# Moving GpSimd weight sums and the first output additions between the first two token groups of a fused macaron block

### Which function is being tuned?

```python
def ternary_quant(w):
    scale = jnp.mean(jnp.abs(w)) + EPS
    q = jnp.clip(jnp.round(w / scale), -1.0, 1.0) * scale
    return w + jax.lax.stop_gradient(q - w)

def _L0_ffn_ref(x, W_up, W_gate, W_down):        # 512 -> 2048 -> 512
    wu, wg, wd = ternary_quant(W_up), ternary_quant(W_gate), ternary_quant(W_down)
    hidden = jax.nn.silu(jnp.einsum('bsd,ed->bse', x, wu)) * jnp.einsum('bsd,ed->bse', x, wg)
    return jnp.einsum('bse,de->bsd', hidden, wd)

x = L0_attn_u
x = x + 0.5 * _L0_ffn_ref(_layernorm(x), W_up, W_gate, W_down)
x = x + _L0_attn_ref(_layernorm(x), ...)         # Mamba, not touched by the change
x = x + 0.5 * _L0_ffn_ref(_layernorm(x), W_up, W_gate, W_down)
```

### Which lines change?

Four edits, all in the first feed-forward part. GpSimd does 11 of its 16 `s_sum` pieces within the direct group instead of 13, at other places, and the other five once the rows of group 2 are written. The first eight `t_sums` pieces are no longer made in the direct group; all sixteen are made in group 1, behind `low_parts` instead of ahead of it, 3, 3, 3, 3 and 4 pieces in the first five block pairs, where before there were 2, 1, 1, 1, 1, 1, 1. The wait for VectorE's `sum_step` ahead of them is gone. VectorE computes the output scale and makes its first addition (`add_tile(0)`) after all four `stats` of group 2 and its variance, instead of the scale ahead of `rows_low(1, 0)` and the addition after two `stats`. TensorE's wait for all sixteen `s_sum` pieces stands ahead of `p7` of block pair 4 instead of behind `p3` of pair 3.

```diff
-                                for i in {0: (0, 1), 1: (2, 3), 2: (4,), 3: (5, 6), 4: (7, 8), 5: (9, 10), 6: (11, 12)}.get(p, ()):
+                                for i in {1: (0, 1, 2), 2: (3,), 3: (4, 5), 4: (6, 7), 5: (8, 9), 6: (10,)}.get(p, ()):
                                     s_sum(i)
-
-                            pool.wait_ge(rl_done, after(2))
-                            t_sums(0, 3)
                             inv_std(2)
-                            pool.wait_ge(rl_done, after(3))
-                            t_sums(3, 5)
+
                             pool.wait_ge(rl_done, after(4))
-                            for i in range(13, 16):
+                            for i in range(11, 16):
                                 s_sum(i)
-                            t_sums(5, 8)
...
                         def seven(g, ln, between=()):
                             for p in range(HK):
-                                for i in between[p:p + 1]:
-
-                                    pool.wait_ge(sum_step, after(4 * (HK * g + p) + 4))
-                                    t_sums(*i)
                                 low_parts(g, p, 0, sums[p % 2])
                                 low_parts(g, p, 1, sums[p % 2])
                                 if p == 5 and ln is not None:
                                     inv_std(ln)
+                                for i in between[p:p + 1]:
+                                    t_sums(*i)
...
-                            seven(1, 3, ((8, 10), (10, 11), (11, 12), (12, 13), (13, 14), (14, 15), (15, 16)))
+                            seven(1, 3, ((0, 3), (3, 6), (6, 9), (9, 12), (12, 16)))
...
-                            out_scales()
                             rows_low(1, 0)
                             rows_start(1, 1)
                             rows_sums(1, 1)
                             rows_low(1, 1)
-                            for c in range(2):
-                                stats(2, c)
-                            add_tile(0)
-                            for c in range(2, CH):
+                            for c in range(CH):
                                 stats(2, c)
                             dve.wait_ge(stat_done, after(3 * CH))
                             dve.wait_ge(rl_done, after(2))
                             variance(2)
+                            out_scales()
+                            add_tile(0)
                             add_tile(1)
...
+                                if first and p == HK // 2:
+                                    pe.wait_ge(s_done, 16)
                                 p7(g, p)
                                 p3(g, p)
-                                if first and p == HK // 2 - 1:
-                                    pe.wait_ge(s_done, 16)
```

### Where does the old version spend its time?

One profiled execution on the slowest core, in us unless ns is written; L12 is line 12 of the kernel. 1 busy time (PEld: TensorE's weight loads), 2 busy tenths in 40 slices (PEclk: granted clock), 3 DMA queues, 4 the chain that ended last, 5 costly groups with the idle time before them and its releaser, 6 DMA issues. The chain is left out here.

```text
span 1795.0 us, 35730 instructions
## 1 busy us (share of the span) xinstructions
PE 1749.3 (97%) x13262; PEld 1287.3 (72%) x13262; DVE 1340.4 (75%) x2316; ACT 943.1 (53%) x1419; POOL 823.2 (46%) x565
## 2 busy tenths in 40 slices
PE   6999999999999989999999999999999999999998
PEld 3578888888888844444444444555888888888887
DVE  7978777787775748778777777557887777877665
ACT  7745647456474455435445535434557465474553
POOL 2856336254262426456456455636244362352533
PEclk9999999999999999999999999999999999999999
DMA  7032120211313031112112111111121311112100
GB/s 328 24 89 43 47 69 29 78 41 47 88 27 115 0 103 33 56 38 65 56 35 67 56 35 45 54 65 42 48 43 47 88 41 47 41 47 65 41 24 24
DMA packets 136028, 104.49 MB, mean 58 GB/s; under 512 B 103952, under 2 KB 103952, under 8 KB 134160
## 3 DMA queue, kind: packets, MB, share of 16 engines
q1 hardware_dynamic: 135952, 103.60, 19.1%
HBM read 49.59 MB, written 25.17 MB: 42 GB/s over the span
## 5 line engine op out<-in xcount | busy, mean ns | idle before, releaser
L474 POOL TENSOR_TENSOR f_hlo<-f_h,f_hhi 128x768 f16<-128x768 f32 x135 | 201.5, 1493 | 604.9 <-ACT f_hhi L651 576.0
L1225 PE MATMUL f_gate_ps<-spare 128*128 128x256 f16 x2688 | 329.7, 272 | 1.2 <-ACT f_gate_ps L719 1.2
L1149 PE MATMUL f_down_ps<-wd,f_hhi 128*128 128x256 fp8e4 x1440 | 318.5, 273 | 0.7 <-DVE xa L846 0.6
L1149 PE MATMUL f_down_ps<-wd,f_hlo 128*128 128x256 fp8e4 x1440 | 318.5, 273 | 0.0
L1225 PEld LDWEIGHTS f_gate_ps<-spare 128*128 128x128 fp8e4 x2688 | 254.8, 97 | 45.9 <-issue 2.2
L1225 PE MATMUL f_up_ps<-spare,wu 128*128 128x256 f16 x1792 | 229.9, 273 | 0.1
L1225 PEld LDWEIGHTS f_up_ps<-spare,wu 128*128 128x128 fp8e4 x1792 | 172.9, 98 | 23.0 <-issue 0.3
L846 DVE SCALAR_TENSOR_TENSOR xa<-f_down_ps,out_scale,xa 128x512 f32<-128x512 f32 x195 | 136.3, 742 | 59.5 <-PE f_down_ps L1149 59.2
L1597 POOL TENSOR_TENSOR s_am<-s_tri,s_al 128x512 f16<-128x512 f16 x128 | 153.1, 1225 | 6.1 <-DVE s_al L1857 6.1
L1149 PEld LDWEIGHTS f_down_ps<-wd,f_hhi 128*128 128x128 f16 x1440 | 140.9, 98 | 18.0 <-issue 1.8
L1149 PEld LDWEIGHTS f_down_ps<-wd,f_hlo 128*128 128x128 f16 x1440 | 140.9, 98 | 16.3
(11 more groups left out here) (230 smaller groups left out, 3298.9 us busy)
## 6 DMA issues: line engine op xcount, KB each, us to landing
res<-xa SPq DMA_DIRECT2D x16, 1024.0 KB, 4.3
xa<-res SPq DMA_DIRECT2D x16, 1024.0 KB, 5.3
xa<-in_u SPq DMA_DIRECT2D x8, 1024.0 KB, 5.2
xa<-res SPq DMA_DIRECT2D x32, 256.0 KB, 2.6
res<-xa SPq DMA_DIRECT2D x32, 256.0 KB, 2.0
spare<-in_w_up SPq DMA_DIRECT2D x4, 1024.0 KB, 10.5
late<-in_w_gate SPq DMA_DIRECT2D x4, 1024.0 KB, 18.1
late<-in_w_in SPq DMA_DIRECT2D x1, 2320.0 KB, 8.2
```

The lines of the kernel that those rows point to most:

```text
L474: last = nc.gpsimd.tensor_tensor(hlo[:, p, a:b, :], src, hhi[:, p, a:b, :], ALU.subtract)
L1149: last = nc.tensor.matmul(at, part[:, p, kind, m * P:(m + 1) * P], wd[:, weight, p, :], start=(p == 0 and part is hhi and (m == 0 or name ...
L1225: last = nc.tensor.matmul(acc[:, j * HT:(j + 1) * HT], w[:, k, e * P:(e + 1) * P], xop[part][:, o, k, :, :], start=(fresh and (j, k, part) ...
```

### How fast was the old version?

| | |
|---|---|
| median of three runs | 1798.07 us (1796.78 to 1799.7) |
| the profiled execution's own time | 1796.78 us |
| its span in the trace | 1795.0 us |
| PE (TensorE matmul) busy | 1749.3 us (97%) |
| DVE (VectorE) busy | 1340.4 us (75%) |
| ACT (ScalarE) busy | 943.1 us (53%) |
| POOL (GpSimd) busy | 823.2 us (46%) |
| mean granted TensorE clock | 0.995 |

### Faster or slower?

New time over old: 1.0055, so slower.

The kernel took 1808.32 us (1806.77 to 1808.89) against 1798.07 us before, each the median of five runs: ratio 1.0055, 95% interval 1.0044 to 1.0067. It became 10 us slower. The profiled execution took 1808.26 us, with a span of 1806.5 us, 11.5 us longer than before.

The account below looks back on a forecast made before the run. The prediction took TensorE to bound the kernel nearly everywhere, so that only its waits count. It summed 1798.1 + 2.5 (last silu, less the head start) + 2 (pair sums) to about 1802.5 us and predicted 1802.3 us, range 1797.8 to 1807.5.

Parts of the forecast that it names:

- The first step: End of the direct group: TensorE's wait for GpSimd's low parts goes, so TensorE restarts some 0.4 to 1 us sooner.
- The second step: Group 1: GpSimd's 7.0 us a pair against TensorE's 6.3 us holds up the last silu, 2.5 us lost after the head start.
- The third step: Group 1: VectorE's pair sums wait for a GpSimd that no longer pauses, 0 to 5 us lost, 2 us likeliest.

### Why was the prediction wrong?

**The main cause.** The change puts eight more of GpSimd's weight sums into group 1, whose block pairs have no room for them: they hold up VectorE's pair sums, or GpSimd's own low parts, and in the end TensorE. In the traces group 1 took 58.0 us before and 72.7 us after. With the weight sums alone moved the kernel took 1810.8 us against 1797.0 us; with all other edits and the weight sums back out of the way it took 1794.6 us against 1796.9 us. Of the 14.7 us, about 10.8 us come with the amount: the same sixteen pieces ahead of the low parts, as the old order had them, still made group 1 69.7 us long, where eight fewer made it 59.0 us. Another 3.0 us come with the order: the old amount behind the low parts gave 61.0 us. The remaining 0.9 us come with the change's other edits.

**How it reaches TensorE.** The prediction said that TensorE bounds the kernel, and that only its waits count. That held, but for what the clock does behind a wait. GpSimd's back-to-back pieces meet VectorE's pair sums, four steps that read two operands in SBUF and take 0.41 to 0.43 us each undisturbed. In the changed kernel each took 1.27 to 1.74 us in pair 1, about as long as the GpSimd instruction beside it, and GpSimd's three pieces took 3.56 us instead of 3.20 us. The sum into PSUM (line 933 of the changed kernel) stands behind the pair sums in VectorE's queue, and TensorE waits for that sum: 3.5, 3.6 and 3.0 us, in pairs 2, 4 and 6. The Trainium skill states this in "SBUF — State Buffer", section "Who interferes with whom": a `tensor_tensor` of VectorE with both inputs in SBUF contends with GpSimd's reads, through a port pair that the two engines share and that is an exclusive lock. The trace agrees: steps of 1.3 us beside pieces of 1.2 us, and 0.42 us where GpSimd is idle. By the same section an instruction with at most one SBUF input, outside the modes in which VectorE uses two ports, does not contend; the trace agrees here as well, as the product into `f_h` with one operand in PSUM (line 951 there) took 0.75 us at 121.7 us, with GpSimd busy, and 0.75 us at 169.2 us, with GpSimd idle.

**The first step, a head start of 0.4 to 1 us from the direct group: the right way, too small.** It was 3.4 us. The wait for the low parts went (1.2 us), as predicted, and the wait for the first addition fell from 2.3 to 1.3 us; but TensorE had entered the down product 0.7 us later than before (78.06 against 77.41 us, a start that lay between 77.4 and 78.3 us in the eight traces), and all told it restarted behind the addition 1.8 us sooner, at 93.47 instead of 95.23 us. Two things made this more than was forecast. The move that had lasted 6.14 us lasted 1.04 us, so VectorE came to its stats 4.4 us sooner (88.87 instead of 93.24 us). And the output scale, counted as new work ahead of the addition, had stood ahead of it before as well, from 84.10 us. The other 1.6 us were not in the sum at all: before, the matmuls behind the 2.3 us wait ran at half the clock for some 3.4 us (the granted clock was 0.51 from 95.2 to 98.6 us), and behind the 1.3 us wait they did not.

**The second step, 2.5 us because GpSimd's low parts hold up the last silu: it did not come in this form.** In the changed kernel ScalarE's silu waits for TensorE and not for GpSimd. The step is true of another kernel: with the pieces ahead of the low parts, the silus waited 14.8 us for GpSimd, and TensorE took 8.3 us a pair instead of 6.3 us. Even there the count of GpSimd's busy time (7.0 us a pair) was too small by 1.3 us, which is about the time for which GpSimd has to wait for the next pair sums.

**The third step, 0 to 5 us and most likely 2 us for pair sums that wait for GpSimd: this is the step that failed, by its size.** The mechanism was named, from a single move that had lasted 6.14 us, but its price was an estimate without a working. All four steps waited, each for another GpSimd instruction, 3.8 us more in two of the pairs and 3.3 us in a third, and TensorE had only 0.3 us of slack against it. That made waits of 10.1 us, where group 1 had 1.2 us before. The other part of the term was missing: behind the first of these waits the granted clock was 0.50 (1.2 GHz) for 5 us, and over the three stretches of 18.8, 17.2 and 15.3 us that follow the waits it averaged 0.85, 0.90 and 0.89. Worked out as lost share times length, that is 2.8 + 1.7 + 1.7 = 6.2 us, an estimate; the waits (8.9 us more) and the clock come to 15.1 us together, beside the 14.7 us measured. In the sum, group 1 stood with 5.3 us of loss (2 us, and 3.3 us for the silu) and lost 14.7 us; the direct group stood with 0.8 us of gain and gained 3.4 us. The 9.4 us missed in the first, less 2.6 us in the second, are within 0.1 us the difference between the 4.5 us of the sum (1802.6 us; the forecast stood at 1802.3 us) and the 11.4 us of the two traces. The time came out 0.8 us above the upper end of the range, 1807.5 us.

**What stays open.** Why two pieces in each of eight pairs cost as much as 3, 3, 3, 3, 4 (1807.4 us against 1808.3 us) is seen but not predicted: four waits of 2.8 us instead of three of 3.0 to 3.6 us. Its executions lay in two places, near 1801.8 us and near 1807.5 us. In the one that was profiled, of the second kind, the matmuls behind the first two waits took 7.1 and 7.0 us where the same work took 5.3 us undisturbed, so the lower clock cost about 3.5 us; whether the faster executions were spared this is not known, as none has a trace. And the order was changed only together with the wait for VectorE's pair sums that stood ahead of the pieces: how the 3.0 us divide between the two was not tested.

### What carries over to other kernels?

Work moved to an engine with idle time is free only if its dependence loop has room: here GpSimd was busy 4.9 us of each 6.3 us pair, but the 1.5 us of idle time was needed, since the next pair sums had to be finished in it. Before placing GpSimd work, look at what VectorE does just then with two SBUF operands, and price every one of those instructions at the length of the GpSimd instruction beside it, not one wait for all. And when a wait of TensorE appears or goes, look at the granted clock behind it, and count the slow or restored matmuls too: here this was 1.6 us of the 3.4 us gained and some 6 us of the 14.7 us lost.

### What did the runs show of the hardware?

In the pair sums the two engines took turns, instruction by instruction: with pieces of 1.07 us on GpSimd, VectorE's steps of 0.42 us came out at 1.31 us and the pieces at 1.19 us, so VectorE paid 0.9 us a step and GpSimd 0.12 us a piece. Not every instruction of VectorE gets in at each boundary: the move of the kernel before waited from 75.74 to 81.88 us, past two ends of GpSimd instructions at about 77.6 and 79.6 us, until GpSimd's run was over at 81.59 us; in the changed kernel the same move took 1.04 us, with GpSimd still busy until 79.3 us. Why it got in there is not shown.

The clock does not follow the length of the wait alone. Behind a wait of 2.34 us in the kernel before the granted clock was 0.51 for 3.4 us. Behind a wait of 3.54 us in the changed kernel the matmuls were slow at once (1.97 us for eight), while with the order alone changed the first eight behind a wait of 2.78 us took 1.20 us, and the granted clock of the 5 us from there was 1.00. With two pieces in each of eight pairs four waits of 2.78 to 2.83 us stood in one kernel: the 15 us around each of the first two had a granted clock of 0.89, and the 20 us around the third, at 161 us, one of 1.00.
